# Summing gathered n-gram rows by gated additions on VectorE instead of products on TensorE, and looking up bytes by three bf16 products

## The chip, the cores and the metric

The kernel runs on one core of a Trainium2 chip. The metric is the device time of one execution in microseconds (us); lower is better. Times before are the median of three runs. The engines are TensorE (PE), VectorE (DVE), ScalarE (ACT), GpSimd (POOL) and SyncE (SP), which issues plain DMAs.

## The reference

One layer on `x`, 8 sequences of 256 bytes, with 128 features. It has a tokenizer, attention and a mixture of experts. The change lies in the tokenizer alone:

```
byte_embeds = byte_emb[bytes_input]                       # table of 64 rows
for i, n in enumerate((3, 4, 5, 6, 7, 8)):
    idx = _ngram_hash(bytes_input, n, 25000)              # float32 weighted sum mod vocab
    e = ngram_emb[i][idx]                                 # 6 tables of 25000 rows of 128
    acc = acc.at[:, :s - n + 1].add(e / n * sigmoid(gates[i]))
ngram_mean = acc / 6
encoded = concat([byte_embeds, ngram_mean]) @ W_enc.T + b_enc
...
h = encoded
h = h + attention(layernorm(h))        # 8 heads, Taylor features, causal
h = h + experts(layernorm(h))          # softmax over tokens, top 1024 tokens of each of 8 experts, gelu
```

The last positions of a sequence have no full n-gram: position 256 - n + 1 and later take nothing from the n-gram of length n.

## The kernel before

The work is written out engine by engine, and every engine runs its list in order; semaphores tie the lists together. The kernel has two stages. In the front stage the eight sequences go one after another through the tokenizer and the attention; in the second stage eight experts run over all tokens on TensorE.

**Index and gather.** At the start VectorE hashes all n-grams in three groups (`HASH_GROUPS`) and adds the first row of each table (`row0`), which gives `index`. GpSimd then issues 96 indirect DMAs (`gather`, L410): one for each sequence, each half of 128 tokens and each of the six n-grams, 128 rows of 128 floats each. Two sequences of rows have room (`rows`, in `arena`). From the third sequence on, a half's six gathers wait until TensorE has summed that half of two sequences earlier (`sums_mm[a]`).

**Sum and encode.** `sum_rows(n, u, par, a)` on TensorE (L1068) multiplies the six gathered tiles of a half by six diagonal matrices of gates (`gate_diag`) and adds them up in PSUM, already transposed. For the second half the diagonals carry zeros where a token has no full n-gram (`gate_tail`). ScalarE copies the sum to `mean_t` (`copy_sums`, L502). `encode(n)` (L1079, L1080) then gives `ps_h`: mean times `encn`, plus a one-hot matrix of bytes (`onehot`, f32) times `byte_table`, one f32 product each for a half.

**The order in the front stage.** `steps` runs `front_only`, then `body(n)` for n = 0 to 7, then `tail_only`. In `body(n)` three sequences overlap: sequence n has its attention scores, its squares and its weighting (`scores`, `square`, `weigh`, `attend`), sequence n + 1 its encoding, first norm and projection (`encode`, `front_norm`, `project`), and sequence n - 1 its division, output projection, second norm and router (`divide`, `output_project`, `tail_norm`, `low_part`, `router`, `maximum`). The rows of sequence n + 2 are also summed there, on TensorE: the first half between `transpose_y` and `scores(n, 2)`, the second behind `attend(n, 0)`. On VectorE `body(n)` reads: divide, front_norm, weigh 0, weigh 1, onehots, weigh 2, tail_norm, weigh 3, odd_keys, low_part, values, maximum. The last two bodies sum no rows, and TensorE does products of the first expert there (`hidden`).

## Time and profile before

| | us |
|---|---|
| three runs: median (lowest to highest) | 372.62 (371.1 to 374.38) |
| the profiled execution, its own time | 372.6 |
| its span, first to last instruction | 370.9 |
| PE busy in the span | 316.8 (85%) |
| DVE busy | 241.6 (65%) |
| ACT busy | 212.4 (57%) |
| POOL busy | 223.8 (60%) |
| mean granted TensorE clock | 0.951 of full speed |

Busy shares are averages over the whole span; the front stage takes about its first 165 us and has other limits than the second stage. TensorE's granted clock has two levels, 1.2 and 2.4 GHz; a mean of 1.00 in a stretch is 2.4 GHz throughout, 0.50 is 1.2 GHz throughout. In a timeline a start and a duration are given for each group of instructions; instructions of one engine overlap in their pipeline, so the pace of an engine is read from start to start.

### The profile page before, as it was taken

The numbers are of one execution on the slowest core, as the hardware profiler recorded it, in microseconds if no ns is written. First come the engines' busy times: TensorE is split into PE (matmuls) and PEld (weight loads), VectorE is DVE, ScalarE is ACT, GpSimd is POOL, SyncE is SP. The second block draws the span as 40 slices with busy tenths as digits, with TensorE's granted clock in tenths as the row PEclk, the third lists the DMA queues.
The fourth block names the chain that finished last, engine by engine and source line by source line (L and its number), as shares of the span: only waits on it lengthen the run. The fifth ranks groups of instructions, "written<-read, shape, count | busy, mean of one in ns | idle before, by whom it ended". The sixth has DMA issues, their size and how long they took to land.

```text
span 370.9 us, 5708 instructions
## 1 busy us (share of the span) xinstructions
PE 316.8 (85%) x1790; PEld 245.8 (66%) x1790; DVE 241.6 (65%) x590; ACT 212.4 (57%) x419; POOL 223.8 (60%) x237
## 2 busy tenths in 40 slices
PE   1036988999999989976889979979999999999995
PEld 0034866767867767643667757757878888888884
DVE  6912155358757656654499898884167787787793
ACT  1202243336545444456977758757779688788860
POOL 7787777777777710012475777757746648474561
PEclk9998889599999997998999999989999999999998
DMA  5552212112111200000000010200634203820003
GB/s 121 167 158 50 54 47 58 50 50 52 50 50 50 57 16 2 1 3 0 0 2 0 16 43 0 57 1 2 243 132 171 57 0 108 316 86 0 0 2 113
DMA packets 14504, 22.10 MB, mean 60 GB/s; under 512 B 2897, under 2 KB 10578, under 8 KB 13394
## 3 DMA queue, kind: packets, MB, share of 16 engines
q1 hardware_dynamic: 11410, 15.53, 12.7%
q0 software_dynamic: 3072, 6.30, 6.7%
q8 instruction: 11, 0.18, 0.2%
q14 instruction: 11, 0.09, 0.1%
HBM read 20.70 MB, written 1.11 MB: 59 GB/s over the span
## 4 chain that ended last, share of the span: by engine, by line
PE 46%; POOL 23%; DVE 10%; issue 10%; ACT 7%; DMA 2%; DVEq 0%; ACTq 0%; POOLq 0%
POOL arena L410 21%; PE psum L1171 12%; PE psum L1172 11%; PE psum L1173 11%; DVE cnt L908 2%; PE psum L1110 2%; ACT psum L613 2%; PE psum L1068 2%; DVE ge L901 2%; DMA arena<-in_table,index 2%; ACT hid_hi L606 2%; ACT hid L613 1%; POOL hid_lo L455 1%; PE psum L1128 1%; DVE hid_lo L858 1%
## 5 line engine op out<-in xcount | busy, mean ns | idle before, releaser
L410 POOL DMA_INDIRECT arena<-in_table,index x96 | 95.9, 999 | 29.7 <-issue 28.3
L858 DVE TENSOR_TENSOR hid_lo<-psum,hid_hi 128x512 fp32r<-128x512 f32 x96 | 62.9, 686 | 43.5 <-ACT psum L613 43.4
L606 ACT ACTIVATE hid_hi<-psum,b_e 128x512 fp32r<-128x512 f32 x80 | 55.8, 697 | 17.1 <-PE psum L1173 16.8
L613 ACT ACTIVATE psum<-psum,b_e 128x512 f32<-128x512 f32 x96 | 63.0, 670 | 0.0
L1171 PE MATMUL psum<-x_hi,w_hi 128*128 128x512 f32 x128 | 52.2, 408 | 2.2 <-DVE hid_lo L858 1.0
L1171 PE MATMUL psum<-hid_hi,w_hi 128*128 128x512 f32 x128 | 52.3, 409 | 0.0
L1172 PE MATMUL psum<-hid_hi,w_lo 128*128 128x512 f32 x128 | 51.1, 399 | 0.0
L1173 PE MATMUL psum<-hid_lo,w_hi 128*128 128x512 f32 x128 | 50.8, 397 | 0.0
L1172 PE MATMUL psum<-x_hi,w_lo 128*128 128x512 f32 x128 | 50.6, 396 | 0.0
L1173 PE MATMUL psum<-x_lo,w_hi 128*128 128x512 f32 x128 | 50.5, 395 | 0.0
L1068 PE MATMUL psum<-arena 128*128 128x128 f32 x192 | 30.1, 319 | 20.2 <-DMA arena<-in_table,index 20.2
L455 POOL TENSOR_TENSOR hid_lo<-hid,hid_hi 128x512 fp32r<-128x512 f32 x32 | 42.7, 1335 | 2.6
L1068 PEld LDWEIGHTS psum<-arena 128*128 128x128 f32 x192 | 27.7, 228 | 22.5 <-issue 18.8
L452 POOL CAST hid_hi<-hid 128x512 fp32r<-128x512 f32 x32 | 20.4, 637 | 30.2 <-ACT hid L613 30.2
L510 ACT ACTIVATE arena<-psum 128x384 f32<-128x384 f32 x64 | 27.8, 486 | 16.1 <-PE psum L1111 16.1
L482 POOL TENSOR_TENSOR acc<-acc,held_part 128x512 f32<-128x512 f32 x16 | 20.7, 1291 | 21.3 <-DVE held_part L1006 21.3
L1171 PEld LDWEIGHTS psum<-x_hi,w_hi 128*128 128x128 f32 x128 | 24.2, 189 | 10.6 <-DVE hid_lo L858 2.8
L468 POOL TENSOR_TENSOR acc<-acc,part 128x512 f32<-128x512 f32 x16 | 20.6, 1288 | 16.3 <-DVE part L969 16.3
L1171 PEld LDWEIGHTS psum<-hid_hi,w_hi 128*128 128x128 f32 x128 | 24.5, 192 | 6.0 <-issue 0.8
L1173 PEld LDWEIGHTS psum<-hid_lo,w_hi 128*128 128x128 f32 x128 | 24.7, 193 | 5.5
L1173 PEld LDWEIGHTS psum<-x_lo,w_hi 128*128 128x128 f32 x128 | 24.1, 188 | 5.9
L1172 PEld LDWEIGHTS psum<-hid_hi,w_lo 128*128 128x128 f32 x128 | 24.7, 193 | 4.9
(171 smaller groups left out, 539.9 us busy)
## 6 DMA issues: line engine op xcount, KB each, us to landing
w_bc<-weights_scratch SPq DMA_DIRECT2D x8, 1024.0 KB, 8.2
w_in<-in_w SPq DMA_DIRECT2D x18, 256.0 KB, 3.2
arena<-in_table,index POOLq DMA_INDIRECT x96, 2.5
out<-w_bc SPq DMA_DIRECT2D x4, 256.0 KB, 2.3
w_bc<-in_x_flat SPq DMA_DIRECT2D x1, 512.0 KB, 5.7
w_bc<-weights_scratch SPq DMA_DIRECT2D x1, 256.0 KB, 4.5
win_i<-in_windows SPq DMA_DIRECT2D x1, 64.0 KB, 1.9
encb<-in_enc_byte_t SPq DMA_DIRECT2D x1, 64.0 KB
```

Of the source, the lines that this page charges most:

```text
L410: nc.gpsimd.indirect_dma_start(rows[:, n % 2, a * NG + k, :], None, table, bass.IndirectOffsetOnAxis(ap=index[:, n * HALVES + a, k:k + 1], ...
L455: nc.gpsimd.tensor_tensor(hid_lo[:, c % 2, f, :], hid[:, f - 2, :], hid_hi[:, c % 2, f, :].bitcast(F32), ALU.subtract)\
L468: nc.gpsimd.tensor_tensor(a, a, part[:, c % 2, :], ALU.add).then_inc(s["acc_ready"], 1)
L482: nc.gpsimd.tensor_tensor(a, a, held_part[:, c % 2, :], ALU.add)\
L510: nc.scalar.activation(probs[:, g, j, :], ps_score(2 * g + j)[:, 0:3 * P], ACT.Square, bias=1.0, scale=0.25).then_inc(s["sq_ready"], 1)
L606: nc.scalar.activation(hid_hi[:, c % 2, f, :], ps_hid[f], ACT.Gelu, bias=bias)
L613: nc.scalar.activation(g, ps_hid[f], ACT.Gelu, bias=bias).then_inc(gelu_ready[f], 1)
L858: V.tensor_tensor(hid_lo[:, c % 2, f, :], ps_hid[f], hid_hi[:, c % 2, f, :].bitcast(F32), ALU.subtract)\
L1068: ins = mm(ps_sums[a], rows[:, par, a * NG + k, :], gate_diag[:, a, k, :], start=k == 0, stop=k == NG - 1)
L1171: mm(o, wh, xh, start=first, stop=False)
L1172: mm(o, wl, xh, start=False, stop=False)
L1173: return mm(o, wh, xl, start=False, stop=last)
```

## The change

Gathers go n-gram by n-gram, both halves together, into a `rows` laid out with the halves of one n-gram side by side; there is one semaphore for each n-gram and buffer. The table gets a row of zeros behind its 150000 rows, and tokens without a full n-gram are pointed at it, by a large `row0` and a minimum against `NO_ROW`. The sum runs on VectorE: for each n-gram one instruction over both halves (128x256), the first a multiplication by its gate, the next five a multiplication and addition into `row_sum`. Each waits for the one before it and counts up `rows_taken`, and this count also frees the rows for the gathers two sequences on. TensorE then only transposes `row_sum` (two transposes), ScalarE copies both halves at once, and `encode` moves behind `scores(n, 1)`. The byte table is split into three bf16 parts, the one-hot matrix is bf16, and the byte lookup is three bf16 products for a half where it was one f32 product. The gate diagonals and `gate_tail` go.

```diff
-            def gather(n, a, k):
+            def gather(n, k):
+                for a in range(HALVES):
...
             for n in range(2, BATCH):
-                for a in range(HALVES):
-                    pool.wait_ge(sums_mm[a], n - 1)
-                    for k in range(NG):
-                        gather(n, a, k)
+                for k in range(NG):
+                    pool.wait_ge(rows_taken, (n - 2) * NG + k + 1)
+                    gather(n, k)
...
@@ block.scalar: body
                 square(n, 0)
                 if front:
+                    copy_sums(n + 1)
                     root(n + 1, 0, "stats_ready", "std_ready")
...
-                if sums:
-                    copy_sums(n + 2, 0)
...
-                if sums:
-                    copy_sums(n + 2, 1)
...
@@ block.vector
-                V.tensor_tensor(index[:, :, first:end], rem, row0[:, :, first:end], ALU.add)\
+                V.tensor_tensor(q, rem, row0[:, :, first:end], ALU.add).then_inc(link.sem, 1)
+                dve.wait_ge(link.sem, link.next())
+                V.tensor_scalar(index[:, :, first:end], q, float(NO_ROW), None, ALU.min)\
                     .then_inc(s["index_ready"], 1)
...
+            def sum_rows(n, u, par, first, end):
+                total = row_sum[:].rearrange("p a d -> p (a d)")
+                for k in range(first, end):
+                    dve.wait_ge(rows_landed[par][k], 16 * HALVES * (u + 1))
+                    row = rows[:, par, k, :, :].rearrange("p a d -> p (a d)")
+                    if k == 0:
+                        if used(n):
+                            dve.wait_ge(sums_mm, n)
+                        ins = V.tensor_scalar(total, row, gate[:, 0:1], None, ALU.mult)
+                    else:
+                        dve.wait_ge(rows_taken, n * NG + k)
+                        ins = V.scalar_tensor_tensor(out=total, in0=row, scalar=gate[:, k:k + 1], in1=total,
+                                                     op0=ALU.mult, op1=ALU.add)
+                    ins.then_inc(rows_taken, 1)
...
             def front_only():
                 onehots(0)
+                sum_rows(0, 0, 0, 0, 2)
                 for e in range(2):
                     first_low_weights(e)
+                sum_rows(0, 0, 0, 2, NG)
                 front_norm(0)
                 onehots(1)
+                sum_rows(1, 0, 1, 0, 3)
                 dve.wait_ge(s["sides_ready"], 1)
                 odd_keys(0)
                 values(0)
+                sum_rows(1, 0, 1, 3, NG)
...
@@ block.vector: body
                 weigh(n, 1)
                 if sums:
                     onehots(n + 2)
+                    sum_rows(n + 2, u + 1, par, 0, 2)
                 weigh(n, 2)
                 if tail:
                     tail_norm(n - 1)
                 weigh(n, 3)
+                if sums:
+                    sum_rows(n + 2, u + 1, par, 2, 4)
                 if front:
                     odd_keys(n + 1)
...
                 if tail and not last_sequence(n):
                     maximum(n - 1)
+                if sums:
+                    sum_rows(n + 2, u + 1, par, 4, NG)
...
@@ block.tensor
-                for k in range(NG):
-                    ins = mm(ps_sums[a], rows[:, par, a * NG + k, :], gate_diag[:, a, k, :],
-                             start=k == 0, stop=k == NG - 1)
-                ins.then_inc(sums_mm[a], 1)
+            def transpose_sums(n):
+                pe.wait_ge(rows_taken, (n + 1) * NG)
+                for a in range(HALVES):
+                    ins = nc.tensor.transpose(ps_sums[:, half(a)], row_sum[:, a, :], ident[:])
+                ins.then_inc(sums_mm, 1)
...
                     mm(ps_h[:, a, :], mean_t[:, half(a)], encn[:], start=True, stop=False)
-                    ins = mm(ps_h[:, a, :], onehot[:, half(a)], byte_table[:], start=False, stop=True)
+                    for part_of in range(3):
+                        ins = mm(ps_h[:, a, :], onehot[:, half(a)], byte_table[:, part_of, :],
+                                 start=False, stop=part_of == 2)
...
@@ block.tensor: body
                 if tail:
                     transpose_o(n - 1)
                 if front:
+                    transpose_sums(n + 1)
+                scores(n, 1)
+                if front:
                     encode(n + 1)
-                scores(n, 1)
                 if tail:
                     transpose_y(n - 1)
-                if sums:
-                    sum_rows(n + 2, u + 1, par, 0)
...
                 attend(n, 0)
-                if sums:
-                    sum_rows(n + 2, u + 1, par, 1)
```

## Rows read from the trace of the kernel before

**Rows 1.** Stretches of the span: length, busy us (instructions) by engine, PEclk, DMA share, GB/s.

```profile
60.00:80.00 20.00, 17.57 (x116) 13.29 (x116) 9.71 (x32) 6.46 (x19) 15.12 (x17) 0.74 0.21 52
80.00:100.00 20.00, 19.23 (x166) 15.32 (x165) 14.68 (x51) 9.79 (x29) 15.43 (x16) 1.00 0.20 52
...
140.00:160.00 20.00, 19.43 (x143) 13.80 (x139) 13.47 (x45) 9.55 (x26) 0.00 (x0) 0.83 0.01 1
```

**Rows 2.** The page's costliest groups: the gathers. Busy us, mean ns, idle before, releaser.

```profile
L410 POOL DMA_INDIRECT arena<-in_table,index x96 | 95.9, 999 | 29.7 <-issue 28.3
```

**Rows 3.** Timeline of GpSimd: start us, us, instruction, idle before it and releaser.

```profile
52.85 1.02 POOL L410 DMA_INDIRECT arena<-in_table,index  x1 [0.30 <-issue]
...
100.53 1.68 POOL L410 DMA_INDIRECT arena<-in_table,index  x1 [0.30 <-issue]
102.52 0.94 POOL L410 DMA_INDIRECT arena<-in_table,index  x1 [0.30 <-issue]
...
130.47 0.94 POOL L410 DMA_INDIRECT arena<-in_table,index  x1 [0.30 <-issue]
```

**Rows 4.** Timeline of TensorE: two sums of rows that waited for a gather.

```profile
63.95 2.45 PE L1068 MATMUL psum<-arena 128*128 128x128 f32 x12 [1.80 <-DMA arena<-in_table,index]
...
133.12 1.58 PE L1068 MATMUL psum<-arena 128*128 128x128 f32 x12 [0.92 <-DMA arena<-in_table,index]
```

**Rows 5.** Timeline of VectorE over one round of the front stage.

```profile
96.23 0.49 DVE L730 BATCH_NORM_STATS2 stats<-psum 128x6 f32<-128x128 f32 x2 [0.67 <-PE psum L1080]
...
99.12 0.29 DVE L780 TENSOR_SCALAR arena<-arena 128x256 f32<-128x256 f32 x1
99.32 0.69 DVE L775 SCALAR_TENSOR_TENSOR arena<-arena,tri 128x512 f32<-128x512 f32 x1
...
100.51 0.68 DVE L775 SCALAR_TENSOR_TENSOR arena<-arena,tri 128x512 f32<-128x512 f32 x1
101.11 0.28 DVE L780 TENSOR_SCALAR arena<-arena 128x256 f32<-128x256 f32 x1
101.31 0.40 DVE L799 TENSOR_TENSOR h<-h,psum 128x256 f32 x1
...
104.75 0.48 DVE L761 TENSOR_SCALAR k_t<-psum,of_side 128x256 f32<-128x256 f32 x1
106.08 0.42 DVE L808 TENSOR_TENSOR x_lo<-psum,x_hi 128x256 f32 x1 [0.85 <-ACT x_hi L532]
...
108.08 0.41 DVE L814 TENSOR_REDUCE mx_seq<-w_bc  x1 [1.24 <-ACT w_bc L537]
...
110.31 0.50 DVE L730 BATCH_NORM_STATS2 stats<-psum 128x6 f32<-128x128 f32 x2 [0.67 <-PE psum L1080]
```

**Rows 6.** Timeline of TensorE in the same round, and two later starts.

```profile
106.65 0.59 PE L1167 MATMUL psum<-xn_t,wr 128*8 128x256 f32 x2 [0.64 <-DVE x_lo L808]
107.17 0.71 PE L1110 MATMUL psum<-q_t,k_t 32*128 32x256 f32 x4
...
108.52 0.39 PE L1079 MATMUL psum<-encn,mean_t 128*128 128x128 f32 x2
...
109.67 0.48 PE L1080 MATMUL psum<-byte_table,onehot 64*128 64x128 f32 x2
110.09 0.71 PE L1110 MATMUL psum<-q_t,k_t 32*128 32x256 f32 x4
...
110.95 0.44 PE L1143 MATMUL psum<-ident,y 128*128 128x128 f32 x2
111.22 1.50 PE L1068 MATMUL psum<-arena 128*128 128x128 f32 x12
112.65 0.71 PE L1110 MATMUL psum<-q_t,k_t 32*128 32x256 f32 x4
...
138.09 0.39 PE L1079 MATMUL psum<-encn,mean_t 128*128 128x128 f32 x2
...
152.59 0.71 PE L1110 MATMUL psum<-q_t,k_t 32*128 32x256 f32 x4
```

**Rows 7.** Timeline of ScalarE: a copy behind a pair of transposes (L1158, started 104.84).

```profile
105.26 0.38 ACT L531 ACTIVATE xn_t<-psum 128x256 f32<-128x256 f32 x1
```

More of the change, by code:

```diff
@@ L236, in lm_layer @@
             "acc_ready", "held_added", "fin_mm", "fin_ready", "stored")
-        sums_mm = [sem(f"sums_mm{a}") for a in range(HALVES)]
-        sums_ready = [sem(f"sums_ready{a}") for a in range(HALVES)]
+        rows_taken, sums_mm, sums_ready = (sem(name) for name in ("rows_taken", "sums_mm", "sums_ready"))
         gelu_ready = [sem(f"gelu_ready{f}") for f in range(FT)]
@@ L243, in lm_layer @@
         low_ready = [sem(f"low_ready{f}") for f in range(FT)]
-        rows_landed = [[sem(f"rows_landed{p}{a}") for a in range(HALVES)] for p in range(2)]
+        rows_landed = [[sem(f"rows_landed{p}{k}") for k in range(NG)] for p in range(2)]
         w_landed = [sem(f"w_landed{p}") for p in range(2)]
@@ L407, in _ @@
             nc.gpsimd.memset(acc[:, middle:], 0.0).then_inc(s["held_added"], 2)
-            def gather(n, a, k):
-                nc.gpsimd.indirect_dma_start(
-                    rows[:, n % 2, a * NG + k, :], None, table,
-                    bass.IndirectOffsetOnAxis(ap=index[:, n * HALVES + a, k:k + 1], axis=0))\
-                    .then_inc(rows_landed[n % 2][a], 16)
+            def gather(n, k):
+                for a in range(HALVES):
+                    nc.gpsimd.indirect_dma_start(
+                        rows[:, n % 2, k, a, :], None, table,
+                        bass.IndirectOffsetOnAxis(ap=index[:, n * HALVES + a, k:k + 1], axis=0))\
+                        .then_inc(rows_landed[n % 2][k], 16)
             pool.wait_ge(s["index_ready"], 1)
-            gather(0, 0, 0)
-            gather(0, 1, 0)
+            gather(0, 0)
             pool.wait_ge(s["index_ready"], 2)
-            gather(0, 0, 1)
-            gather(0, 1, 1)
-            gather(1, 0, 0)
-            gather(1, 1, 0)
+            gather(0, 1)
+            gather(1, 0)
             pool.wait_ge(s["index_ready"], 3)
-            for a in range(HALVES):
-                for k in range(2, NG):
-                    gather(0, a, k)
-            for a in range(HALVES):
-                for k in range(1, NG):
-                    gather(1, a, k)
+            for k in range(2, NG):
+                gather(0, k)
+            for k in range(1, NG):
+                gather(1, k)
             for n in range(2, BATCH):
-                for a in range(HALVES):
-                    pool.wait_ge(sums_mm[a], n - 1)
-                    for k in range(NG):
-                        gather(n, a, k)
+                for k in range(NG):
+                    pool.wait_ge(rows_taken, (n - 2) * NG + k + 1)
+                    gather(n, k)
             def low_weights(e, par):
@@ L704, in _ @@
             dve.wait_ge(link.sem, link.next())
-            V.tensor_tensor(gate_tail[:], gate[:], tail_mask[:], ALU.mult).then_inc(link.sem, 1)
-            dve.wait_ge(link.sem, link.next())
-            for a, g in enumerate((gate, gate_tail)):
-                for k in range(NG):
-                    last = V.tensor_scalar(gate_diag[:, a, k, :], ident[:], g[:, k:k + 1], None, ALU.mult)
-            last.then_inc(s["diags"], 1)
             V.tensor_reduce(of_head[:], ident[:].rearrange("p (h r) -> p h r", r=FEAT), AX.X, ALU.add)\
@@ L1056, in _ @@
             mm(ps_table, ones[0:1, 0:BYTES], benc[:], start=False, stop=True).then_inc(s["table_mm"], 1)
[L1057 to L1070 removed]
+            def transpose_sums(n):
[3 more added lines that the diff above has]
+                ins.then_inc(sums_mm, 1)
             def encode(n):
[L1073 to L1074 removed]
+                pe.wait_ge(sums_ready, n + 1)
                 pe.wait_ge(s["onehot_ready"], n + 1)
@@ L1189, in front_only @@
             def front_only():
-                for a in range(HALVES):
-                    sum_rows(0, 0, 0, a)
+                transpose_sums(0)
                 pe.wait_ge(s["table_ready"], 1)
@@ L1196, in front_only @@
                 project(0)
-                for a in range(HALVES):
-                    sum_rows(1, 0, 1, a)
                 pe.wait_ge(s["in_wo"], 16)
@@ L1364 @@
         "x_flat": x.reshape(TILES * P),
-        "table": np.asarray(L0_tok_ngram_emb).reshape(NG * VOCAB, D),
+        "table": np.concatenate([np.asarray(L0_tok_ngram_emb).reshape(NG * VOCAB, D),
+                                 np.zeros((1, D), np.float32)]),
         "gates": np.asarray(L0_tok_ngram_gates),
```

57 lines of the change are left out of this document (25 added, 32 removed).

## The prediction

> **What bounds the kernel now.** I read the table of stretches first. From 80 to 100 us TensorE is busy 19.2 of 20 us at full clock, VectorE 14.7 and GpSimd 15.4 [rows 1]; the 15.4 counts 16 gathers without the gaps between them. The groups by cost give the gaps: 96 gathers take 95.9 us, and 28.3 us more pass as "issue", so that GpSimd needs 1.3 us for each and waits for nobody [rows 2]. Its timeline gives the pace of the whole stage: the last gather of the third sequence starts at 52.85, that of the eighth at 130.47, five sequences in 77.6 us or 15.5 us a sequence [rows 3].
>
> Against this stands what the other engines need for a sequence. From one `bn_stats` of a fresh encoding (96.23) to the next (110.31) pass 14.08 us, in a round in which no sum waited for rows [rows 5]. TensorE fills that round but for 0.64 us in front of the router [rows 6]. In other rounds it waits for a gather, 1.80 us at 63.95 and 0.92 us at 133.12 [rows 4]. So the gathers at 15.5 set the pace, and the compute ring at 14.1 follows with 1.4 us to spare. That is a narrow margin, and the change adds work to one part of this ring and takes it from another. Behind the front stage nothing is changed, so what the front gains or loses I carry to the end in full.
>
> **What TensorE loses.** A sum of one half takes 1.43 us from start to start (111.22 to 112.65), two of them 2.86 us a round [rows 6]. In their place come two transposes, 0.27 us (110.95 to 111.22). The f32 byte product takes 0.42 us (109.67 to 110.09). No row shows a bf16 product of this shape, so three of them lie between nothing (a gain of 0.42) and three times half a product, one recorded instruction (0.63, a loss of 0.21); I take a gain of 0.2, for two halves 0.4 a round. TensorE's work in a round falls from 13.44 us (14.08 less 0.64) to 10.4. While it waits for others this is worth nothing by itself.
>
> **What VectorE gains.** Six instructions of 128x256. The first is of the kind of L780, 0.20 us from start to start (99.12 to 99.32). The other five have two inputs; the nearest are L799 of the same size, 0.40 us, and L775 of twice the size, 0.60 from start to start (100.51 to 101.11) [rows 5]. Each must wait for the one before, so I take the full duration and 0.04 for the semaphore: 0.45 each at the end of a chain. Bounds are 0.30 (half of L775) and 0.68 (all of it). By their places that is 0.7 us behind `onehots`, 0.9 behind `weigh(n, 3)` and 0.85 behind `maximum`.
>
> **The ring with the change,** from `bn_stats`, full clock, rows already landed. To `odd_keys` it took 8.52 us (96.23 to 104.75); with 0.7 and 0.9 it is 10.1. The 0.85 that VectorE waited for `x_hi` in front of `low_part` is now covered by the second pair of sums, and `transpose_x2` no longer stands behind a sum on TensorE; so `low_part` starts at 10.5 and ends at 10.9, and the router starts at 11.05. From router to `maximum` pass 1.43 us (106.65 to 108.08), which is a chain through TensorE and ScalarE and stays: 12.5. Its length 0.35 and the last two sums 0.85 give 13.7. Now comes the new wait: `transpose_sums(n + 2)` can't start before the last sum. Transposes 0.27 (and a semaphore, 0.05), then `scores` pair 1, 0.86 (110.09 to 110.95), in whose shade ScalarE's copy lies (0.38 [rows 7]), then encoding to `bn_stats`, 1.79 before (108.52 to 110.31), 1.4 with the bf16 parts: 16.3 us. What waits meanwhile is `divide` and `front_norm` on VectorE, and `root` and `square(n, 1)` on ScalarE behind the copy of the sums. So the ring is 16.3, longer than the gathers' 15.5: the bound moves from GpSimd to VectorE and its way round through TensorE.
>
> **The sum at full clock.** The rows of the third sequence land about 2.65 us after the last gather's start (130.47 to the sum at 133.12 [rows 3, 4]), at 55.5. The index takes one more VectorE instruction ahead of the first gather; I take 0.25 us, between none and the 0.29 of L780 [rows 5]. The last sum, transposes, scores and encoding add 3.05: the third sequence's `bn_stats` is at 58.8. Five rings of 16.3 give 140.3 for the eighth. Before, it was at 138.09 + 1.79 = 139.9 [rows 6]: a loss of 0.4. The seventh round has no sums in either kernel. Before, it took 12.7 us from there to the next scores at 152.59, with the clock at a mean of 0.83 between 140 and 160, which is 6.8 us at half clock [rows 1]. After, it has 8.52 less `onehots` (0.26), 0.4, 0.4, 0.15 and 0.52 for the router (106.65 to 107.17): 9.7 at full clock, and 11.5 if a stretch at half clock falls into it again. A gain of 1.2 (up to 3.0). At full clock in rounds two to six the change gives -0.8 us.
>
> **The clock.** TensorE's granted clock has two levels. Behind the wait of 1.80 us at 63.95 the sum took 2.45 us where 1.50 is usual, and the mean of 0.74 from 60 to 80 means 10.4 us at half clock [rows 1, 4, 6]. The wait of 0.92 at 133.12 had no such effect, and the seventh round, where TensorE doesn't wait but has no sums to do, lost 6.8 us to it. The changed rounds have both: no sums on TensorE, and 5.9 us of waiting (16.3 less 10.4) in pieces: in front of `transpose_x`, say, VectorE's norm takes 2.3 us (96.23 to 98.52, which is 99.12 less 0.60 [rows 5]), in which TensorE has 1.1 us of transposes and scores, and much the same holds in front of `transpose_x2`, the router and the sums. I expect a stretch of about 6.8 us at half clock in three rounds of four. Each withholds 3.4 us of TensorE work; the waits hide some of it, but transposes, scores and encoding (2.5 us) lie on the ring, as do router and `transpose_x2`. I put 1.9 of 3.4 on the ring: 1.4 us a round, over five rounds 7. Bounds: 0 (no such stretch) and 3.0 a round, 15.
>
> The forecast: 372.6 - 0.8 + 7 = 378.8; the profiled execution's own 372.6 (span 370.9) is the median of the runs, so nothing is shifted. I round to 378.5.
>
> **Rivals.**
> 1. *The clock holds.* The ring is 16.3 but stretches at half clock are rare, as from 80 to 100 us, where it is 1.00 [rows 1]. Then -0.8: 371.8, no change that can be seen. For it: TensorE stays nearly as busy by time in the pieces it has. Against it: the seventh round before.
> 2. *The gathers stay the bound,* which is the faster side. If sums cost 0.30 rather than 0.45, or the waits that I keep on VectorE (0.85 for `maximum`) are filled, the ring is at or under 15.5 (0.75 less for five sums gives 15.55), and the clock must hold too. Then the eighth `bn_stats` comes 3.05 behind its rows: 133.1 + 0.25 + 3.05 = 136.4 where it was 139.9, and with the seventh round's 1.2 the time is 367.9. It decides from a ring of 15.5.
> 3. *The sums hold up the gathers.* The gather at 100.53 took 1.68 us where the next took 0.94; L775 (two SBUF inputs) ran from 100.51 and L780 behind it until 101.39 [rows 3, 5]. So a VectorE instruction can hold a gather at its start. Were each of 42 sums (seven sequences) to hold one gather for 0.41, the last rows would land 17.2 us later, and the time would be 372.6 + 17.2 - 3.5 - 1.2 = 385.1 (3.5 is the 139.9 - 136.4 of rival 2). Against it: once the ring is the bound, the gathers run ahead and can lose 0.8 us a sequence for nothing; and the weighing, with eight such instructions a round, left the pace at 15.5 against 12 times 1.24 (0.94 + 0.30), so 0.6 a round.
>
> The Trainium skill (SBUF — State Buffer, Who interferes with whom) says that a VectorE instruction with two SBUF inputs contends with a GpSimd instruction that reads SBUF, and that the second to start is blocked until the first ends. By that rule this change speaks against itself where the gathers are the bound. The gather of 1.68 us agrees; the mean of 0.999 us over all 96 [rows 2] shows that most gathers miss the moment at which it bites.
>
> **How the numbers follow.** Forecast (374.5 to 386): 0.5, of which a fifth lies within 1%. The clock holds (370 to 374): 0.25. Gathers stay the bound (366.5 to 369.5): 0.15. Gathers held up (381 to 389): 0.1. About 1%, 3.7 us, is what the runs before (371.1 to 374.4) can tell from no change. Faster by more than that: nearly all of rival 2, 0.14. Slower: 0.4 and 0.1. Within: the rest, 0.36. The range leaves out the lower part of rival 2 and the top of rival 3 and of the forecast: 367.5 to 386.
>
> **What would show it.** Right: in the changed trace GpSimd waits for VectorE (`rows_taken`) in front of gathers of the later sequences; `bn_stats` to `bn_stats` is 16 to 18 us; TensorE's idle time in front of L1068's successor, the transposes of the sums, is released by VectorE and not by a DMA; PEclk between 60 and 140 us falls well under 1.00. Wrong: gathers without waits until about 131 us and the transposes released by landings (rival 2); PEclk at 1.00 (rival 1); many gathers over 1.2 us (rival 3). The forecast falls if the six sums take much less than 2.45 us a round or if TensorE's clock doesn't mind.

## The result and the profile after

The changed kernel takes 386.9 us (386.33 to 387.75), the kernel before on the same chip 372.09 (371.1 to 374.38): a ratio of 1.040 [1.036, 1.045], slower by 4%. The direction was forecast and 378.5 us was not; the measured time lies 0.9 us above the range. The profiled execution took 387.2 us, its span is 385.5 where it was 370.9, and its mean granted clock 0.889 where it was 0.951.

Where do the 14.6 us of span arise? The marks are the `bn_stats` of a sequence's fresh encoding on VectorE, as in [rows 5]. First VectorE's timeline of the changed kernel: the marks of the third to the eighth sequence, and one round with its waits (start us, us, instruction, idle before it and releaser).

```profile
58.24 0.49 DVE L737 BATCH_NORM_STATS2 stats<-psum 128x6 f32<-128x128 f32 x2 [2.10 <-PE psum L1087]
...
96.12 0.49 DVE L737 BATCH_NORM_STATS2 stats<-psum 128x6 f32<-128x128 f32 x2 [1.91 <-PE psum L1087]
...
104.84 0.17 DVE L750 RECIPROCAL rstd<-std 128x2 f32<-128x2 f32 x1 [1.26 <-ACT std L509]
106.41 0.99 DVE L723 SCALAR_TENSOR_TENSOR row_sum<-arena,gate,row_sum 128x256 f32<-128x256 f32 x2
107.33 0.48 DVE L768 TENSOR_SCALAR k_t<-psum,of_side 128x256 f32<-128x256 f32 x1
...
109.71 0.41 DVE L821 TENSOR_REDUCE mx_seq<-w_bc  x1 [1.25 <-ACT w_bc L531]
110.05 0.98 DVE L723 SCALAR_TENSOR_TENSOR row_sum<-arena,gate,row_sum 128x256 f32<-128x256 f32 x2
...
114.75 0.50 DVE L737 BATCH_NORM_STATS2 stats<-psum 128x6 f32<-128x128 f32 x2 [2.89 <-PE psum L1087]
...
133.21 0.49 DVE L737 BATCH_NORM_STATS2 stats<-psum 128x6 f32<-128x128 f32 x2 [2.05 <-PE psum L1087]
...
151.58 0.49 DVE L737 BATCH_NORM_STATS2 stats<-psum 128x6 f32<-128x128 f32 x2 [2.06 <-PE psum L1087]
...
160.95 0.17 DVE L750 RECIPROCAL rstd<-std 128x2 f32<-128x2 f32 x1 [2.80 <-ACT std L509]
```

The third mark, at 58.24, is 2.8 us earlier than before (61.08), and the eighth, at 151.58, is 11.7 us later (139.88). The five rounds between 58.24 and 151.58 take 18.67 us each (18.4 to 19.5); before, five took 78.8 (61.08 to 139.88), or 15.76 each. The seventh round ends with the next scores at 165.89: 14.3 us, before 12.7. The rest of the span is 219.6 us, before 218.3. So 11.7 + 1.6 + 1.3 = 14.6: most of the loss arises while sums are made.

TensorE's timeline of the changed kernel shows the other half of the same round, a byte product ahead of it, and the scores that end the seventh round.

```profile
94.94 0.34 PE L1087 MATMUL psum<-byte_table,onehot 64*128 64x128 bf16 x3
95.21 0.49 PE L1085 MATMUL psum<-encn,mean_t 128*128 128x128 f32 x2
...
108.28 0.59 PE L1174 MATMUL psum<-xn_t,wr 128*8 128x256 f32 x2 [0.87 <-DVE x_lo L815]
...
111.08 0.44 PE L1076 MATMUL psum<-ident,row_sum 128*128 128x128 f32 x2 [0.77 <-DVE row_sum L723]
111.45 0.71 PE L1118 MATMUL psum<-q_t,k_t 32*128 32x256 f32 x4
112.31 0.70 PE L1085 MATMUL psum<-encn,mean_t 128*128 128x128 f32 x2
112.94 0.50 PE L1087 MATMUL psum<-byte_table,onehot 64*128 64x128 bf16 x3
113.37 0.79 PE L1085 MATMUL psum<-encn,mean_t 128*128 128x128 f32 x2
...
165.89 0.71 PE L1118 MATMUL psum<-q_t,k_t 32*128 32x256 f32 x4
```

The new wait is where the forecast put it: VectorE's last two additions (110.05) end at 111.03, and the transposes of the sums start at 111.08, released by VectorE and by no landing. From there to the next mark pass 3.67 us, where 2.6 was forecast; the clock falls on the way, for three products of the lookup take 0.27 us from start to start at 94.94 and 0.43 at 112.94. The engines by stretch answer to [rows 1] (length, busy us and instructions of PE, PEld, DVE, ACT and POOL, granted clock, DMA share, GB/s).

```profile
60.00:80.00 20.00, 18.04 (x103) 12.57 (x102) 12.90 (x43) 7.64 (x22) 15.43 (x16) 0.67 0.22 54
80.00:100.00 20.00, 17.72 (x110) 12.46 (x108) 14.00 (x45) 8.39 (x23) 15.71 (x15) 0.76 0.18 47
...
58.00:152.00 94.00, 84.66 (x504) 58.42 (x504) 62.37 (x202) 35.43 (x95) 58.06 (x57) 0.71 0.16 40
152.00:166.00 14.00, 12.77 (x71) 8.70 (x71) 8.23 (x28) 5.46 (x15) 0.00 (x0) 0.63 0.00 1
```

From 80 to 100 us the clock was 1.00 [rows 1] and is 0.76; over the five rounds it is 0.71, where the kernel before has 0.94 (61 to 140 us). TensorE has fewer instructions there and is hardly less busy by time: each takes longer. How the clock reaches the ring is told by ScalarE's timeline of the changed kernel in the round shown:

```profile
101.95 0.87 ACT L504 ACTIVATE arena<-psum 128x384 f32<-128x384 f32 x2 [2.04 <-PE psum L1119]
103.97 0.38 ACT L519 ACTIVATE q_t<-psum 128x256 f32<-128x256 f32 x1 [1.15 <-PE psum L1100]
104.25 0.47 ACT L520 ACTIVATE k_t<-psum,of_side 128x256 f32<-128x256 f32 x1
104.61 0.20 ACT L509 ACTIVATE std<-vareps 128x2 f32<-128x2 f32 x1
```

The square root for the second norm stands behind the copies of queries and keys; these wait for TensorE's projection, which runs at half clock (the four products of the keys and queries take 1.87 us, from 101.86 to 103.73; in the kernel before, at clock 1.00, they take 0.97, from 86.82 to 87.79). The variance was ready at 103.58 (103.41 + 0.17), the root comes at 104.61, and VectorE has waited 1.26 us when it goes on at 104.84. The chain of work that ended last goes the same way through this round: TensorE's scores, transposes and projections from 97.95 to 103.95, the two copies and the root on ScalarE, then VectorE. VectorE's groups of the changed kernel from 58 to 152 us have the sum of this wait (busy us, mean ns, idle before, releaser):

```profile
L750 DVE RECIPROCAL rstd<-std 128x2 f32<-128x2 f32 x10 | 1.7, 166 | 9.2 <-ACT std L509 9.2
```

That is 1.26 to 2.00 in each of the five rounds, and 2.80 follow in the seventh. In the kernel before, VectorE's timeline has the same wait at 0.27 in four rounds and long in two, which are shown with one of the four:

```profile
73.96 0.17 DVE L743 RECIPROCAL rstd<-std 128x2 f32<-128x2 f32 x1 [2.58 <-ACT std L515]
...
88.95 0.17 DVE L743 RECIPROCAL rstd<-std 128x2 f32<-128x2 f32 x1 [0.27 <-ACT std L515]
...
148.09 0.17 DVE L743 RECIPROCAL rstd<-std 128x2 f32<-128x2 f32 x1 [1.86 <-ACT std L515]
```

GpSimd has not much changed. From the last gather of the third sequence (52.16) to that of the eighth (132.19) it takes 16.0 us a sequence, before 15.5. Its group answers to [rows 2], its last gather and one that the profile puts behind an addition, at the usual idle time of 0.30, to [rows 3]; the first fence is the page, the second its timeline.

```profile
L411 POOL DMA_INDIRECT arena<-in_table,index x96 | 97.9, 1020 | 29.3 <-issue 26.8
```

```profile
47.65 1.42 POOL L411 DMA_INDIRECT arena<-in_table,index  x1 [0.30 <-DVE row_sum L723]
...
129.37 1.26 POOL L411 DMA_INDIRECT arena<-in_table,index  x1 [0.30 <-issue]
...
132.19 0.95 POOL L411 DMA_INDIRECT arena<-in_table,index  x1 [0.30 <-issue]
```

The last gather starts at 132.19 where it started at 130.47, 19.4 us ahead of the mark that needs its rows. The gathers no longer set the end of the front stage.

### The profile page after: what moved, and what is told of

Same layout as the page of the kernel before. It is cut to its first block, busy times and chain, and to the rows that moved or that the text cites. A ratio compares the mean times of both kernels' runs of the same rounds, so it can differ in the third digit from the quotient of the medians.

```text
span 385.5 us, 5440 instructions
## 1 busy us (share of the span) xinstructions
PE 325.0 (84%) x1630; PEld 241.1 (63%) x1630; DVE 259.4 (67%) x631; ACT 212.0 (55%) x411; POOL 226.1 (59%) x236
## 4 chain that ended last, share of the span: by engine, by line
PE 56%; DVE 19%; ACT 9%; issue 7%; POOL 5%; DMA 2%; DVEq 0%; ACTq 0%; POOLq 0%
PE psum L1178 11%; PE psum L1179 11%; PE psum L1180 11%; PE psum L1118 6%; DVE row_sum L723 3%; POOL arena L411 3%; DVE cnt L924 2%; PE psum L1085 2%; PE psum L1119 2%; PE psum L1099 2%; ACT psum L601 2%; DVE ge L917 2%; PE psum L1100 2%; ACT hid_hi L594 2%; PE psum L1087 1%
## 5 line engine op out<-in xcount | busy, mean ns | idle before, releaser
L411 POOL DMA_INDIRECT arena<-in_table,index x96 | 97.9, 1020 | 29.3 <-issue 26.8
L594 ACT ACTIVATE hid_hi<-psum,b_e 128x512 fp32r<-128x512 f32 x80 | 55.8, 698 | 17.0 <-PE psum L1180 16.8
L1178 PE MATMUL psum<-hid_hi,w_hi 128*128 128x512 f32 x128 | 53.3, 417 | 0.0
L1179 PE MATMUL psum<-x_hi,w_lo 128*128 128x512 f32 x128 | 50.7, 396 | 0.0
L1180 PE MATMUL psum<-x_lo,w_hi 128*128 128x512 f32 x128 | 50.7, 396 | 0.0
L1118 PE MATMUL psum<-q_t,k_t 32*128 32x256 f32 x128 | 37.3, 542 | 2.1 <-ACT arena L504 1.8
L463 POOL TENSOR_TENSOR acc<-acc,part 128x512 f32<-128x512 f32 x16 | 20.7, 1291 | 16.7 <-DVE part L985 16.7
L1178 PEld LDWEIGHTS psum<-hid_hi,w_hi 128*128 128x128 f32 x128 | 25.3, 198 | 6.1 <-issue 0.7
L1179 PEld LDWEIGHTS psum<-x_hi,w_lo 128*128 128x128 f32 x128 | 24.1, 189 | 5.2
```

The source lines that it names most:

```text
L411: nc.gpsimd.indirect_dma_start(rows[:, n % 2, k, a, :], None, table, bass.IndirectOffsetOnAxis(ap=index[:, n * HALVES + a, k:k + 1], axis=0))\
L463: nc.gpsimd.tensor_tensor(a, a, part[:, c % 2, :], ALU.add).then_inc(s["acc_ready"], 1)
L594: nc.scalar.activation(hid_hi[:, c % 2, f, :], ps_hid[f], ACT.Gelu, bias=bias)
L1118: mm(o, k[:, half(0)], q, start=True, stop=True)
L1178: mm(o, wh, xh, start=first, stop=False)
L1179: mm(o, wl, xh, start=False, stop=False)
```

## The experiments

The theory: the additions and their place make a ring of 16.3 to 16.8 us, longer than the gathers' 15.5, and TensorE, short of work and made to wait, falls to half clock, which puts some 2 us more on each round. Rivals: the round of 18.7 comes from the order of the waits alone, and the clock is a symptom; or one part (VectorE's new work, TensorE's missing work, the lookup, held gathers) does it by itself. All kernels at a glance; each ratio is against runs of the kernel before made beside it, and the last three columns are from one profiled execution of each kernel. "Round" is the mean of five, from the third mark to the eighth; "clock" is TensorE's over them; "seventh" is from the eighth mark to the scores.

| kernel | us, median (lowest to highest) | ratio to before [95%] | round | clock | seventh |
|---|---|---|---|---|---|
| before | 372.1 (371.1 to 374.4) | | 15.76 | 0.94 | 12.7 |
| after | 386.9 (386.3 to 387.8) | 1.040 [1.036, 1.045] | 18.67 | 0.71 | 14.3 |
| a_fill | 382.5 (376.8 to 386.1) | 1.018 [1.008, 1.029] | 18.20 | 0.87 | 14.1 |
| a_short | 375.5 (373.7 to 377.3) | 1.008 [1.001, 1.014] | 17.83 | 0.75 | 11.2 |
| a_early | 378.7 (376.8 to 380.9) | 1.017 [1.010, 1.023] | 16.93 | 0.80 | 14.1 |
| b_two | 371.1 (369.4 to 372.3) | 0.996 [0.990, 1.001] | 16.30 | 0.83 | 9.7 |
| a_fill2 | 397.2 (391.1 to 400.3) | 1.071 [1.059, 1.083] | 18.23 | 0.89 | 16.1 |
| a_early_fill2 | 391.0 (388.3 to 391.2) | 1.049 [1.038, 1.060] | 18.61 | 0.82 | 13.0 |
| b_fill6 | 372.5 (370.6 to 374.5) | 1.000 [0.996, 1.004] | 15.54 | 1.00 | 11.5 |
| b_bf16 | 372.7 (371.0 to 377.6) | 1.002 [0.997, 1.007] | 15.51 | 0.98 | 12.8 |
| b_add | 374.1 (371.5 to 375.8) | 1.003 [0.999, 1.008] | 16.39 | 0.94 | 9.9 |
| b_add_two | 377.6 (377.1 to 378.5) | 1.015 [1.010, 1.020] | 17.12 | 0.80 | 9.9 |
| a_spread | 373.0 (369.8 to 375.6) | 1.002 [0.998, 1.006] | 16.37 | 0.79 | 14.0 |
| a_spread_fill | 371.3 (368.4 to 374.5) | 0.995 [0.992, 0.998] | 16.09 | 1.00 | 10.9 |

**a_fill**: the changed kernel with TensorE kept busy by six products of constants at each of the two places of the old sums.

```diff
+            def keep_busy(n, bank):
...
+                for k in range(NG):
+                    mm(psum[:, bank, 0:P], ident[:], tri[:, 0, :], start=k == 0, stop=k == NG - 1)
...
+                if sums:
+                    keep_busy(n, 3)
...
+                if sums:
+                    keep_busy(n, 0)
```

> The changed kernel, and TensorE does twelve f32 products of constants (128x128 by 128 columns) in each of the six rounds that sum rows, at the two places where the kernel before had its sums; nobody reads them. Clock theory (the ring over VectorE is 16.3 us at full clock, and the rest up to the measured 18.7 us a round comes from TensorE at half clock): the granted clock from 60 to 140 us goes back to 0.95 or more, bn_stats to bn_stats is 16 to 16.5 us, the time is 375 us (five rounds of 2.4 us less). Order theory (the ring is 18.7 us by its waits, the clock only goes with it): 2.9 us more TensorE work a round can only lengthen it, 387 us or more.

382.5 us, with wide runs; the profiled one is the longest of them. Adding work to TensorE makes the kernel faster, which the theory of the order alone excludes, but the clock came back in part only (0.87). Where it came back most, at 0.94 and 0.96, two rounds took 16.7 and 17.2 us (79.67 to 96.40 to 113.61).

**a_short**: the five additions over 32 of 256 columns, with all waits kept.

```diff
-                        ins = V.scalar_tensor_tensor(out=total, in0=row, scalar=gate[:, k:k + 1], in1=total,
+                        ins = V.scalar_tensor_tensor(out=total[:, 0:32], in0=row[:, 0:32],
+                                                     scalar=gate[:, k:k + 1], in1=total[:, 0:32],
```

> The changed kernel, with the five additions of each sum over 32 of their 256 columns (the other columns take only the first n-gram), so that VectorE's part of the ring is about 1.2 us shorter and all else stays. If VectorE's length is on the ring: five rounds of about 1.2 us less, 381 us. If TensorE at half clock alone sets the ring: 386 to 387 us.

375.5 us, less than the 381 expected. Over the five rounds the 25 additions take 6.2 us for 12.0. Of the 10.0 us by which the profiled span is shorter, the five rounds give 4.2 (5 x 0.84) and the seventh 3.1, which the edit does not touch: the clock there is 0.85 for 0.63. The rest lies ahead of the third mark (0.8) and behind the front stage (1.9). So the additions' duration is a large part of the loss, in part directly and in part, it seems, through the clock; the two are not separated here.

**a_early**: the last two additions stand in front of `maximum`.

```diff
-                if tail and not last_sequence(n):
-                    maximum(n - 1)
                 if sums:
                     sum_rows(n + 2, u + 1, par, 4, NG)
+                if tail and not last_sequence(n):
+                    maximum(n - 1)
```

> The changed kernel, with the last two additions of a round moved from behind the maximum to in front of it, where VectorE waits 1.25 us for ScalarE's copy of the logits. If the new wait (the transposes of the sums behind the last addition at the end of VectorE's round) is on the ring: about 0.85 us a round less, 383 us. If TensorE at half clock alone sets the ring: 386 to 387 us.

378.7 us, where 383 was expected: 8 us of 15 come back by moving two instructions. TensorE's timeline of this kernel, from a router to the transposes of the sums:

```profile
105.07 0.59 PE L1174 MATMUL psum<-xn_t,wr 128*8 128x256 f32 x2 [0.57 <-DVE x_lo L815]
...
106.94 0.38 PE L1076 MATMUL psum<-ident,row_sum 128*128 128x128 f32 x2
```

The round falls by 1.74. The additions now end some 1.6 us sooner behind the router, since the wait of 1.25 and the 0.34 of `maximum` (109.71 to 110.05) no longer stand ahead of them, but TensorE had waited for them for only 0.77: from router to transposes pass 1.87 us where 2.80 passed (108.28 to 111.08), and that 0.93 is near the 0.85 expected. The transposes no longer wait in any of the five rounds. The remaining 0.8 goes with the clock (0.80 for 0.71): VectorE waits 5.8 us for `std` in the five rounds where it waited 9.2.

**b_two**: the kernel before with two of six products in each sum, which starves TensorE and nothing else.

```diff
-                for k in range(NG):
+                for k in (0, NG - 1):
```

> The kernel before, with two of the six products of each sum on TensorE (four n-grams are left out of the sum; they are gathered all the same), so that TensorE has 1.9 us less work a round and VectorE nothing more. If less work on TensorE lowers its clock: the granted clock from 80 to 140 us, 1.00 before, falls under 0.9, and the time goes up in spite of less work, to 373 to 378 us. If the clock only follows VectorE's longer ring: 1.00, and 371 to 372 us.

371.1 us, no slower. Less TensorE work does bring the clock down by itself, from 0.94 to 0.83; the stretches by engine of this kernel:

```profile
60.00:141.00 81.00, 71.95 (x519) 51.99 (x518) 50.73 (x170) 35.47 (x100) 57.36 (x55) 0.83 0.18 46
```

It cost nothing that can be told: three rounds took 17.3 to 18.9 us, then two, at clock 1.00, took 13.3 and 13.7. While the compute ring is shorter than the gathers, what a slow stretch loses is caught up: the eighth mark stands 9.41 us behind the start of the last gather (141.51 less 132.10), just as before (139.88 less 130.47), and in b_bf16, b_fill6 and b_add it is 9.37 to 9.42. In these five kernels the gathers set it. The seventh round, with the same code as before, took 9.7 us at clock 1.00 in this execution, where the kernel before took 12.7 at 0.73; so its time hides some 3 us.

**b_add**: the kernel before with the six VectorE instructions, in the places of the change, on constants; no other engine waits for them. `add_constants` is `sum_rows` on `tri` in place of rows.

```diff
                     onehots(n + 2)
+                    add_constants(n, 0, 2)
...
+                if sums:
+                    add_constants(n, 2, 4)
...
+                if sums:
+                    add_constants(n, 4, NG)
```

> The kernel before, sums on TensorE as before, and VectorE does six further instructions of the change's kind and size on constants in each of the six rounds that sum rows, at the places of the change; nobody waits for them. If VectorE's 2.4 us a round are the cause by themselves: rounds of over 17 us and 383 us or more. If they need the lower clock or the wait of TensorE to do harm: TensorE's work and so its clock stay (1.00 from 80 to 140 us), the ring comes to 15.7 us, about the gathers' pace, and the time is 372 to 375 us.

374.1 us, at most 0.8% slower. The stretches of this kernel over its five rounds:

```profile
61.00:143.00 82.00, 72.97 (x602) 55.77 (x600) 63.32 (x200) 35.96 (x100) 57.37 (x55) 0.94 0.16 46
```

VectorE is busy 63.3 us where b_two has 50.7, and the clock stays at 0.94. Its eighth mark is 3.4 us later than before because its last gather is (133.88 for 130.47). The mean gather takes 1034 ns, for 999 to 1024 in the four kernels that add nothing on VectorE, so additions that hold up gathers may be part of it; that is not shown. The seventh round took 9.9 us at clock 1.00, as in b_two.

**b_add_two**: both edits in one kernel.

> The same with two of the six products of each sum on TensorE (four n-grams are left out of the sum). It has the changed kernel's loss of TensorE work for the most part and its VectorE work, but no wait of TensorE for VectorE's additions. If clock and VectorE's work together make the changed kernel slow: clock under 0.85 from 60 to 140 us, rounds of 17.5 us or more, 380 us or more. If the wait is needed: 371 to 374 us as without the additions.

377.6 us, +1.5% where the parts alone give -0.4% and +0.3%, of which neither can be told from nothing. The stretches over its five rounds:

```profile
60.00:146.00 86.00, 75.52 (x524) 54.62 (x524) 63.77 (x200) 35.47 (x100) 56.61 (x55) 0.80 0.15 43
```

It lies between the two expectations. The eighth mark is 13.8 us behind the start of the last gather (146.17 less 132.35): the ring has lost its slack to VectorE, and now each slow stretch counts. The changed kernel's span is 10.1 us longer still: 5.4 at the eighth mark, and 4.4 in the seventh round, where neither kernel has sums. That the 5.4 are the wait of TensorE for the last addition, which this kernel doesn't have, is argued and not shown alone: it also keeps four of the twelve products.

**b_bf16**: the kernel before with the lookup in three bf16 products and a bf16 one-hot, nothing else.

```diff
-                    ins = mm(ps_h[:, a, :], onehot[:, half(a)], byte_table[:], start=False, stop=True)
+                    for part_of in range(3):
+                        ins = mm(ps_h[:, a, :], onehot[:, half(a)], byte_table[:, part_of, :],
+                                 start=False, stop=part_of == 2)
```

> The kernel before with the second part of the change alone: three bf16 products for the byte lookup, sums on TensorE as before. If the gathers are the bound and this part is only 0.4 us less TensorE work a round: 371 to 373 us, no difference that can be told. If the small loss of work on TensorE alone lets the clock fall: 374 us or more.

372.7 us: no difference.

**a_fill2**: the changed kernel with products of constants where TensorE waits: 2 in front of the transposes of the sums, 3 in front of `transpose_x`, 4 behind `attend(n, 0)`, 3 in front of the router, the seventh round included.

```diff
+                    keep_busy(n, 0, 2)
                     transpose_sums(n + 1)
...
+                    keep_busy(n, 3, 3)
...
+                if front:
+                    keep_busy(n, 0, 4)
...
+                if front and tail:
+                    keep_busy(n, 0, 3)
```

> The changed kernel, and TensorE does twelve f32 products of constants a round where it waits in the changed trace: two in front of the transposes of the sums, three in front of the transposes of the first norm, four behind the first attend, three in front of the router; in the seventh round too. Clock theory: with the waits filled the granted clock is 0.95 or more from 60 to 160 us, the rounds are 16.3 to 16.8 us, the seventh round is 2 us shorter, and the time is 387 minus five times 2.1 minus 2, so 374 us. Order theory (rounds of 18.7 us by their waits): 387 us or more. If the first filling helped only by chance of the clock's phase: rounds that differ by more than 1 us, as there.

397.2 us (391.1 in the profiled execution, the fastest): as a remedy it fails, and the time alone would speak for the order. As a measurement it is the best of all, since one execution holds rounds at either clock with the same code. Its VectorE timeline and its stretches:

```profile
60.49 0.50 DVE L737 BATCH_NORM_STATS2 stats<-psum 128x6 f32<-128x128 f32 x2 [2.08 <-PE psum L1093]
...
77.21 0.49 DVE L737 BATCH_NORM_STATS2 stats<-psum 128x6 f32<-128x128 f32 x2 [2.05 <-PE psum L1093]
...
94.01 0.49 DVE L737 BATCH_NORM_STATS2 stats<-psum 128x6 f32<-128x128 f32 x2 [1.91 <-PE psum L1093]
...
101.73 0.17 DVE L750 RECIPROCAL rstd<-std 128x2 f32<-128x2 f32 x1 [0.27 <-ACT std L509]
...
110.79 0.50 DVE L737 BATCH_NORM_STATS2 stats<-psum 128x6 f32<-128x128 f32 x2 [2.05 <-PE psum L1093]
...
121.63 0.17 DVE L750 RECIPROCAL rstd<-std 128x2 f32<-128x2 f32 x1 [2.68 <-ACT std L509]
...
131.30 0.50 DVE L737 BATCH_NORM_STATS2 stats<-psum 128x6 f32<-128x128 f32 x2 [2.06 <-PE psum L1093]
```

```profile
62.00:110.00 48.00, 43.86 (x362) 32.51 (x363) 36.02 (x114) 21.13 (x56) 36.73 (x38) 1.00 0.20 50
112.00:130.00 18.00, 17.05 (x110) 13.02 (x110) 11.56 (x35) 7.08 (x19) 13.77 (x14) 0.72 0.18 48
```

At clock 1.00 three rounds take 16.72, 16.80 and 16.78 us, with the fillings in them; at 0.72 the next takes 20.51. The order of all waits is the same, so the order does not make the 18.7 by itself: the rival falls. Of the 3.7 us between the two, 2.4 stand in the wait for `std`, 0.27 against 2.68: the same door by which the clock entered the changed kernel. The fillings run at half clock too and stand on this way, so 3.7 is more than the clock costs without them.

**a_early_fill2**: a_early and a_fill2 together.

> The filling of the waits and the last two additions in front of the maximum, both in the changed kernel. If VectorE's ring at full clock (16.3 us, here about 0.85 less) and the clock are the two causes and add up: rounds of 15.5 to 16 us, so that the gathers are nearly the bound again, and 369 to 371 us, at or just under the kernel before. If either alone was the cause: no better than the better of the two alone.

391.0 us, far from the 369 to 371 expected if the two causes add up. By round the clock is 0.74 to 0.90. Filling does not hold the clock here, and once it is down the fillings are work at half clock in front of work that others wait for.

**b_fill6**: the kernel before with twelve products of constants in the seventh round, at the places that the sums leave empty.

```diff
+                elif front:
+                    keep_busy(n, 3, NG)
...
+                elif front:
+                    keep_busy(n, 0, NG)
```

> The kernel before, with two times six f32 products of constants on TensorE in the seventh round, where no rows are summed, at the places of the sums. If missing work on TensorE is what lowered the clock there (0.83 from 140 to 160 us): 1.00 there, and 1 to 2 us less for 2.9 us more work, 371 us. If the clock fell for another reason: 0.83 as before, and 372 to 375 us.

372.5 us, no gain to be seen. In the profiled execution the clock is 1.00 from 140 to 160 and the round takes 11.5 us for 12.7, so with the products the drop of [rows 1] is gone. That the missing products made it is not shown: b_two, b_add and b_add_two do not have them in this round either, and their clock there is 1.00. The fillings take back a part, and 1.2 us is no more than single runs differ by.

**a_spread**: a_early, with the additions laid out singly or in pairs in the places where VectorE waits.

```diff
+                if sums:
+                    sum_rows(n + 2, u + 1, par, 0, 1)
...
-                    sum_rows(n + 2, u + 1, par, 0, 2)
+                    sum_rows(n + 2, u + 1, par, 1, 3)
...
-                    sum_rows(n + 2, u + 1, par, 2, 4)
+                    sum_rows(n + 2, u + 1, par, 3, 4)
...
-                if tail and not last_sequence(n):
-                    maximum(n - 1)
                 if sums:
                     sum_rows(n + 2, u + 1, par, 4, NG)
+                if tail and not last_sequence(n):
+                    maximum(n - 1)
```

The first of them stands between `divide` and `front_norm`.

> The changed kernel, with the additions laid into VectorE's waits: the first n-gram in front of the first norm, two behind the one-hot matrix, one behind the last weighing, two in front of the maximum. By the ring: 15.3 us at full clock, the gathers' pace, and about 17 at the clock of the changed kernel; 372 to 378 us, under the 378.7 of the last two additions moved alone. If the length of VectorE's round doesn't matter any more and only TensorE's clock is left: 378 to 380 us.

373.0 us: all but 0.2% of the loss is gone with the same instructions on the same engines. The clock over the rounds is still 0.79, yet the round takes 16.4 us. In none of the five rounds does TensorE wait for the additions in front of the transposes, where the changed kernel waits 0.57 to 0.77 us each time.

**a_spread_fill**: a_spread with a_fill's twelve products, in every round that has an encoding.

> The same with twice six f32 products of constants on TensorE in the rounds of the front stage, at the places where the kernel before had its sums. If the clock holds by them: rounds at the gathers' pace of 15.5 us and 369 to 372 us. If they are only more work for TensorE, as the filling of the waits was in its slower half: 380 us or more.

371.3 us, 0.5% less than the kernel before. The interval excludes 1, but this is the best of many kernels tried, and so small a step does not count as faster. The stretches over its five rounds, and its VectorE groups of the additions (busy us, mean ns, idle before, releaser):

```profile
57.00:138.00 81.00, 72.54 (x627) 54.54 (x626) 61.52 (x201) 35.29 (x95) 58.90 (x57) 1.00 0.17 48
```

```profile
L723 DVE SCALAR_TENSOR_TENSOR row_sum<-arena,gate,row_sum 128x256 f32<-128x256 f32 x40 | 19.2, 479 | 12.4 <-DMA arena<-in_table,index 11.5
...
L720 DVE TENSOR_SCALAR row_sum<-arena,gate 128x256 f32<-128x256 f32 x8 | 2.8, 349 | 7.2 <-DMA arena<-in_table,index 7.2
```

The same groups of the changed kernel:

```profile
L723 DVE SCALAR_TENSOR_TENSOR row_sum<-arena,gate,row_sum 128x256 f32<-128x256 f32 x40 | 19.2, 481 | 7.9 <-DMA arena<-in_table,index 6.3
...
L720 DVE TENSOR_SCALAR row_sum<-arena,gate 128x256 f32<-128x256 f32 x8 | 2.8, 354 | 0.0
```

The clock is 1.00 over the rounds, and VectorE waits 18.7 us (11.5 + 7.2) for rows to land where it waited 6.3 in the changed kernel. The start of the last gather and the eighth mark, from its GpSimd and VectorE timelines:

```profile
132.02 0.94 POOL L411 DMA_INDIRECT arena<-in_table,index  x1 [0.30 <-issue]
...
138.00 0.49 DVE L737 BATCH_NORM_STATS2 stats<-psum 128x6 f32<-128x128 f32 x2 [1.65 <-PE psum L1095]
```

The mark is 5.98 us behind the gather, and for the third sequence it is 5.97 (57.54 less 51.57); gathers and rounds both take 16.09 us a sequence. So the gathers are the bound again, and the 5.7 us from gather to mark that the forecast's second rival took (2.65 and 3.05) was near.

## Why the prediction was wrong, step by step

*The ring at full clock, 16.3.* Near: three rounds of a_fill2 at clock 1.00 take 16.7 to 16.8 with fillings in them. An addition takes 0.48 us by the groups (0.45 at the end of a chain was forecast: the pair at 110.05 takes 0.98). The three bf16 products take 0.27 us (94.94 to 95.21) for 0.42, a gain of 0.15 (0.2 forecast), and no time when tried alone. The longer index cost next to nothing: the first gather starts at 6.26, before at 6.60; in the other kernels with it at 6.25 to 6.90. The third mark is at 58.24, forecast 58.8.

*The clock, 1.4 us a round.* This is the term that was mis-sized. The mean round is 18.67, so the clock is worth 1.9 (above the 16.8 of a_fill2) to 2.4 (above 16.3): with 0.6 gained at the start, 4.3 of the missing 8.4 us (386.9 less 378.5). Two choices failed. "A stretch of about 6.8 us at half clock in three rounds of four": it is every round, and the mean of 0.71 means 54 of 94 us at half clock, 11 a round (58% of 18.67). And "1.9 of 3.4 on the ring" was made up of TensorE's own steps on the way: transposes, scores, encoding, router. What was not on the list is ScalarE's `root` behind the copies of queries and keys. Of the 9.2 us that VectorE waits for `std` in five rounds, 1.35 (5 x 0.27) is the wait at full clock, so some 7.9, or 1.6 a round, come in there. Where a slow stretch falls decides where it costs: in a_fill's first and fourth rounds (18.6 and 18.1 us, clock 0.87 and 0.88) that wait is 0.27, and in the first the way from the transposes to the mark takes 4.7 us (74.94 to 79.67) for 2.6 forecast, the path that the forecast had listed. The rows of before had the sign: the same wait is 2.58 in the round of the slow stretch in [rows 1] and 0.27 in the next. The own bound of 3.0 a round held.

*The seventh round, a gain of 1.2.* It lost 1.6, which is 2.8 of the missing 8.4. The forecast took 9.7 us at full clock and 11.5 with one stretch at half clock. The full-clock price was near: b_two and b_add, which leave this round as it was before, took 9.7 and 9.9 in their profiled executions. But the clock from 152 to 166 is 0.63, some 10 us at half clock, and VectorE waited 2.80 us for `std`; the round took 14.3. From the seventh round of before the forecast had concluded that missing sums bring the half clock; the same code ran at 1.00 in b_two and b_add, so this round's clock is not settled by its own work, and what does settle it stays open.

*"Behind the front stage nothing is changed."* True of the code; the rest of the span still took 219.6 us for 218.3, the last 1.3. In the other kernels, with the same code there, it is 217.7 to 219.5, and 221.7 and 222.3 in a_fill2 and a_early_fill2. A mark at one place is carried to the end with an uncertainty of about 1 us.

*The new wait and who is next.* Right: VectorE's additions end last, the transposes wait for them. The wait itself was 0.57 to 0.77 us a round, and a_early, which takes it away, gives back 0.93 in the round shown and the rest by the clock. The forecast sign that GpSimd would wait for `rows_taken` ahead of later gathers failed: five gathers have an addition as releaser, all with the usual 0.30 us of idle time, and the last gather is 1.7 us late (132.19 for 130.47), though the ring had by then lost far more. The room for two sequences of rows let the gathers run on.

*The rivals.* The clock holds: refuted by 0.71. The gathers stay the bound: refuted for the change, reached by a_spread_fill. The sums hold up the gathers: the mean gather took 1020 ns for 999, 2.0 us over 96, and with the last gather 19.4 us ahead of its mark none of it lies on the path. Even the 2.0 is not shown to be the additions' doing, since b_two, b_fill6 and b_bf16 have 1016 to 1024 without them. The gather at 129.37 took 1.26 us, where 0.95 is usual, while the pair of additions at 129.34 ran. The Trainium skill (SBUF — State Buffer, Who interferes with whom) has a VectorE instruction with two SBUF inputs contend with a GpSimd instruction that reads SBUF: this gather agrees; the one at 110.51, which began during the pair at 110.05, took 0.95 all the same.

*Either alone?* By whole times the loss is no sum of parts. VectorE's work alone costs at most 0.8%, TensorE's missing work alone nothing that can be told, both 1.5%, the whole change 4.0%; the same work in VectorE's gaps 0.2%. But in the profiled executions of the first three the seventh round is some 3 us shorter than before, at clock 1.00; a sum of the two parts counts that twice, and without it the excess of both over the sum is not clear of noise. What is shown: the place of the additions sets most of the time, and at one order the clock is worth 3.7 us a round, with the fillings in it (a_fill2).

What stays open: why the clock fell midway through a_fill2, whose fillings were the same in each round; and how the 2.4 us a round divide between clock and ring in the changed kernel itself, which has no round at full clock: the 1.9 and 2.4 are bounds from another kernel and from the forecast.

## What to carry to other kernels

Moving work to a less busy engine lengthens the ring if it lands between two steps that already wait for each other; put it where that engine waits, which here was worth 14 us with the same instructions. When work is taken from TensorE, price the granted clock for every round, and follow it past TensorE: into each engine whose in-order list has a copy of TensorE's output ahead of something that the ring needs. A short compute ring behind a slower stream of gathers hides all this, so one edit at a time may show nothing; look then at how far the marks stand behind the last gather, and not at the time alone.

## What the hardware did that was not expected

Taking products from TensorE lowered its granted clock with all other work unchanged: 0.83 in b_two, where four of six products of each sum are missing, for 0.94 to 1.00 in before, b_bf16 and b_fill6, which have all six in these rounds. Giving it products back did not always bring it back whole: 1.00 with a_spread_fill, but 0.87 in a_fill, and in a_fill2 a fall to 0.72 at about 112 us after 48 us at 1.00, with the same list in each round and TensorE busy 95% of the time (17.05 of 18 us) at the lower clock. The seventh round of the kernel before ran at 0.73, and the same code at 1.00 in b_two and b_add. Busy time by itself thus tells little of the clock in these rows: the five rounds after the change had TensorE busy 90% (84.66 of 94 us) at 0.71, the rounds of a_spread_fill 90% (72.54 of 81) at 1.00.
